# A graph transformer layer on one core: edge lists on another queue, an early root table, zero products ahead, and a padded table of expert rows

### Which function is being tuned?

```python
edge_index = jnp.stack([src, dst])
xn = _layernorm(x)
# graph part: K = 4 heads of R = 16
ZU = jnp.einsum('nd,kdr->knr', xn, U)
zs, zd = ZU[:, src, :], ZU[:, dst, :]
logits = (zs * zd).sum(-1) / 4
exp_l = jnp.exp(logits - segment_max(logits, dst)[:, dst])
alpha = exp_l / (segment_sum(exp_l, dst)[:, dst] + 1e-16)
agg = segment_sum(alpha[..., None] * zs, dst)
# then products with U and Dmat, and a relu
x = x + gnn(xn, agg) + linear_attention_and_mlp(xn)
# experts: the best 2 of 8 for each node
t = _layernorm(x)
probs = softmax(t @ router_w.T); rw, re = top_k(probs, 2); rw = rw / rw.sum(-1)
x = x + t + sum_e combine[:, e] * (gelu(t @ w1[e] + b1[e]) @ w2[e] + b2[e])
```

### What does the change do?

The loads of the two edge lists move from ScalarE's queue to SyncE's, behind the loads of x. The three small loads of the neighbours' edges go to SyncE behind the stores of the zu table, and VectorE's wait for them stands later. ScalarE runs one root on a tile of ones before the first real one. TensorE multiplies a tile of zeros by itself 90 times before its first wait for data, into a bank that nothing reads at that time. The table of expert rows has 128 partitions' worth of rows for each choice instead of 125; two small stores zero the rest, and each group is loaded back in one transfer of 128 partitions instead of two of 112 and 13.

```diff
--- before.py
+++ after.py
@@ -48,6 +48,7 @@
 HCH = EP // HCE
 
 
+WARM = 90
 KV_FIRST = 5
 STEPS = 12
 STEP_FILL, STEP_PRODUCT, STEP_LOGIT, STEP_MAX, STEP_WEIGHT, STEP_SCAN, STEP_END = 0, 4, 5, 6, 7, 8, 11
@@ -103,6 +104,7 @@
 ST = (TOP * N + X * 127) // 128
 PIECE = 10
 ZERO_AT, ZERO = 2056, EP
+YN = 128 * T
 ZEROS = EP * KR // ZERO
 RING = 4
 
@@ -121,7 +123,7 @@
         zu_dram = nc.dram_tensor("zu_table", (N, KR), F32).ap()
         zd_dram = nc.dram_tensor("zd_rows", (ROWS, KR), F32).ap()
         xn2_dram = nc.dram_tensor("xn2_table", (N, D), F32).ap()
-        y_dram = nc.dram_tensor("expert_rows", (TOP * N, D), F32).ap()
+        y_dram = nc.dram_tensor("expert_rows", (TOP * YN, D), F32).ap()
         st_dram = nc.dram_tensor("edge_states", (ROWS, SW), F32).ap()
 
 
@@ -169,8 +171,8 @@
         y_ring = zd_buf[:, X * 2 * D:X * 2 * D + RING * D].rearrange("p (s f) -> p s f", f=D)
         xT_flat = xT[:, :, :].rearrange("p c n -> p (c n)")
         back = [b.rearrange("p (k t f) -> p k t f", k=TOP, f=D)
-                for b in [edge_flat[0:P, g * TOP * GT * D:(g + 1) * TOP * GT * D] for g in range(G - 1)]
-                + [xT_flat[0:P, 0:TOP * GT * D]]]
+                for b in [edge_flat[:, g * TOP * GT * D:(g + 1) * TOP * GT * D] for g in range(G - 1)]
+                + [xT_flat[:, 0:TOP * GT * D]]]
 
         xT_bf = xT_flat.bitcast(BF16)
         hot_lane = [xT_bf[0:P, n * PIECE * 128:(n + 1) * PIECE * 128].rearrange("p (m b) -> p m b", b=128) for n in range(2)]
@@ -320,10 +322,10 @@
 
         x_in = [sem(f"x_in{g}") for g in range(G)]
         dst_in, src_in, near_in = sem("dst_in"), sem("src_in"), sem("near_in")
-        near_clear = sem("near_clear")
+        near_clear, warm_ready = sem("near_clear"), sem("warm_ready")
         u_in, gnn_in, mix_in, moe_in = sem("u_in"), sem("gnn_in"), sem("mix_in"), sem("moe_in")
         const_pool, const_ready = sem("const_pool"), sem("const_ready")
-        zero_ready, zero_stored = sem("zero_ready"), sem("zero_stored")
+        zero_ready, zero_stored, pad_stored = sem("zero_ready"), sem("zero_stored"), sem("pad_stored")
         vch, pch = sem("vector_chain"), sem("pool_chain")
         stat_ready, root_ready = sem("stat_ready"), sem("root_ready")
         xn_ready, xn_turned, xT_ready = sem("xn_ready"), sem("xn_turned"), sem("xT_ready")
@@ -428,13 +430,25 @@
             for g in range(G):
                 for a, b in PARTS:
                     sp.dma_start(acc[a:b, g * GT:(g + 1) * GT, :], x_v[a:b, g * GT:(g + 1) * GT, :]).then_inc(x_in[g], 16)
+            sp.wait_ge(near_clear, 7)
+            for a, b in EDGE_PARTS:
+                sp.dma_start(dst_i[a:b, :], dst_v[a:b, :]).then_inc(dst_in, 16)
+            sp.dma_start(dst_i[FULL:Q, 0:REST], dst_rest).then_inc(dst_in, 16)
+            for a, b in EDGE_PARTS:
+                sp.dma_start(src_i[a:b, :], src_v[a:b, :]).then_inc(src_in, 16)
+            sp.dma_start(src_i[FULL:Q, 0:REST], src_rest).then_inc(src_in, 16)
             for g in range(G):
                 sp.wait_ge(zu_ready, (g * GT + GT - 1) // 2 + 1)
                 for a, b in PARTS:
                     sp.dma_start(zu_v[a:b, g * GT:(g + 1) * GT, :], zu_sb[a:b, g * GT:(g + 1) * GT, :]).then_inc(zu_stored, 16)
+            sp.dma_start(prev_last[1:Q, :], dst_v[:, EP - 1:EP], allow_slow_non_contiguous=True).then_inc(near_in, 16)
+            sp.dma_start(next_first[0:FULL - 1, :], dst_v[1:FULL, 0:1], allow_slow_non_contiguous=True).then_inc(near_in, 16)
+            sp.dma_start(next_first[FULL - 1:FULL, :], dst_rest[:, 0:1]).then_inc(near_in, 16)
             sp.wait_ge(zero_ready, 1)
             zeros = hbuf[0:Q, ZERO_AT:ZERO_AT + ZERO].rearrange("p (a f) -> p a f", a=1)
             sp.dma_start(zd_v.rearrange("p (a f) -> p a f", f=ZERO), zeros.to_broadcast([Q, ZEROS, ZERO])).then_inc(zero_stored, 16)
+            for k in range(TOP):
+                sp.dma_start(y_v[P:128, k, :, :], zeros[0:128 - P, :, 0:D].to_broadcast([128 - P, T, D])).then_inc(pad_stored, 16)
             sp.wait_ge(bias_split, 1)
             for n in range(3):
                 sp.dma_start(bias3[n:n + 1, :], bias_parts[:, n, :]).then_inc(bias_in, 16)
@@ -472,9 +486,9 @@
 
             for s in range(RING):
                 sp.wait_ge(y_out[s], 16 * (ST // RING))
+            sp.wait_ge(pad_stored, 16 * TOP)
             for g in range(G):
-                for a, b in PARTS:
-                    sp.dma_start(back[g][a:b], y_v[a:b, :, g * GT:(g + 1) * GT, :]).then_inc(back_in[g], 16)
+                sp.dma_start(back[g], y_v[:, :, g * GT:(g + 1) * GT, :]).then_inc(back_in[g], 16)
             for g in range(G):
                 sp.wait_ge(acc_step, T + (g + 1) * GT * TOP)
                 for a, b in PARTS:
@@ -574,7 +588,7 @@
                     pool.wait_ge(y_ready, o + 1)
                     gp.indirect_dma_start(
                         out=y_dram, out_offset=bass.IndirectOffsetOnAxis(ap=out_row[:, o:o + 1], axis=0),
-                        in_=y_ring[:, o % RING, :], in_offset=None, bounds_check=TOP * N - 1, oob_is_err=False).then_inc(y_out[o % RING], 16)
+                        in_=y_ring[:, o % RING, :], in_offset=None, bounds_check=TOP * YN - 1, oob_is_err=False).then_inc(y_out[o % RING], 16)
 
 
         @block.scalar
@@ -599,16 +613,8 @@
             for h in range(2):
                 act.dma_start(U_sb[:, h, :].rearrange("p (k r) -> p k r", r=R),
                               U[:, h * 128:(h + 1) * 128, :].rearrange("k p r -> p k r")).then_inc(u_in, 16)
-            act.wait_ge(near_clear, 7)
-            for a, b in EDGE_PARTS:
-                act.dma_start(dst_i[a:b, :], dst_v[a:b, :]).then_inc(dst_in, 16)
-            act.dma_start(dst_i[FULL:Q, 0:REST], dst_rest).then_inc(dst_in, 16)
-            for a, b in EDGE_PARTS:
-                act.dma_start(src_i[a:b, :], src_v[a:b, :]).then_inc(src_in, 16)
-            act.dma_start(src_i[FULL:Q, 0:REST], src_rest).then_inc(src_in, 16)
-            act.dma_start(prev_last[1:Q, :], dst_v[:, EP - 1:EP], allow_slow_non_contiguous=True).then_inc(near_in, 16)
-            act.dma_start(next_first[0:FULL - 1, :], dst_v[1:FULL, 0:1], allow_slow_non_contiguous=True).then_inc(near_in, 16)
-            act.dma_start(next_first[FULL - 1:FULL, :], dst_rest[:, 0:1]).then_inc(near_in, 16)
+            act.wait_ge(warm_ready, 2)
+            sc.activation(fixl[:, 0, :], fixl[:, 1, :], ACT.Sqrt)
             layernorm_roots(0)
             for q in range(NP):
                 n = PAIRS[q][0] // GT + 1
@@ -798,6 +804,9 @@
         def _(pe):
             mm = nc.tensor.matmul
             tr = nc.tensor.transpose
+            pe.wait_ge(warm_ready, 1)
+            for n in range(WARM):
+                mm(bank[7][0:P, 0:P], zero_b[:, :], zero_b[:, :], start=True, stop=True)
             pe.wait_ge(const_pool, 2)
             pe.wait_ge(u_in, 32)
 
@@ -1090,6 +1099,8 @@
                 link(v.reciprocal(rstd[:, g * GT:(g + 1) * GT, :], sd[:, g * GT:(g + 1) * GT, :]))
 
 
+            v.memset(zero_b[:], 0.0).then_inc(warm_ready, 1)
+            v.memset(fixl[:, 0:2, :], 1.0).then_inc(warm_ready, 1)
             dve.wait_ge(x_in[0], PART_INC)
             layernorm_stats(0, 0)
             for g in range(G):
@@ -1112,7 +1123,6 @@
             dve.wait_ge(const_pool, 7)
             link(v.memset(ones[:], 1.0), False)
             link(v.memset(shift[:], -0.05), False)
-            link(v.memset(zero_b[:], 0.0), False)
             link(v.tensor_copy(iota_f[:], iota_i[:]), False)
             link(v.tensor_copy(rank8[:, 0, :], rank8_i[:]), False)
             link(v.tensor_copy(part_row[:], part_row_i[:]), False)
@@ -1125,7 +1135,6 @@
                 link(v.tensor_copy(eye2[:, c, c * 128:(c + 1) * 128], ident[:, :]), c == 1)
             v.memset(KVT[:], 0.0).then_inc(const_ready, 1)
             dve.wait_ge(dst_in, EDGE_INC)
-            dve.wait_ge(near_in, 48)
             link(v.tensor_copy(dst_f[:], dst_i[:]))
             link(v.tensor_scalar(quo_i[:], dst_f[:], 1.0 / T, -(T - 1) / 2.0 / T, ALU.mult, ALU.add))
             link(v.tensor_copy(quo_f[:], quo_i[:]))
@@ -1146,6 +1155,7 @@
                 v.tensor_tensor(oh_t[c % 2], rem_b[:, c * HCE:(c + 1) * HCE, :].to_broadcast([Q, HCE, T]),
                                 iota_psum[0:Q, 0:T].rearrange("p (a b) -> p a b", a=1).to_broadcast([Q, HCE, T]), ALU.is_equal).then_inc(hot_ready, 1)
 
+            dve.wait_ge(near_in, 48)
             link(v.tensor_copy(edge_f[:, 0:1], prev_last[:]), False)
             link(v.tensor_copy(edge_f[:, 1:2], next_first[:]))
             cont_in, cont_out, whole, joins, pos, tmp = (cont[:, n:n + 1] for n in range(6))
@@ -1550,7 +1560,7 @@
             link(v.scalar_tensor_tensor(slot_v[:], slot_i, float(T), slot_v[:], ALU.mult, ALU.add))
             link(v.tensor_tensor(slot_v[:], slot_v[:], slot_c[:], ALU.add))
             link(v.tensor_scalar(in_row[:], slot_v[:], -1.0, 0.0, ALU.add, ALU.max), False)
```

(6 more changed lines are left out.)

### What did one profiled run look like?

The page is one execution under the profiler, slowest core; times in us unless marked ns, Lnnn a source line. Parts: engine busy times, 40 slices in busy tenths (PEclk is TensorE's granted clock), DMA queues, the critical chain, the costliest instruction groups (busy, mean ns, idle before and its releaser), DMA issues.

```text
span 936.3 us, 8822 instructions
## 1 busy us (share of the span) xinstructions
PE 516.8 (55%) x2319; PEld 360.0 (38%) x2320; DVE 617.7 (66%) x1663; ACT 204.9 (22%) x460; POOL 575.7 (61%) x607
## 2 busy tenths in 40 slices
PE   1937766647850475737710483204993388888810
PEld 1927752223320234323400241203783276666610
DVE  3699964698972894779902997992776833333336
ACT  1304001131111210240102102000346243333300
POOL 1067777777777777777777777705600667777710
PEclk9955555765765575555555556556885599999965
DMA  6189210414411414122411441121280023233368
GB/s 158 24 300 380 57 25 23 145 27 143 153 33 27 144 27 159 26 82 90 158 26 27 139 158 28 27 120 25 48 311 28 23 85 96 91 98 97 93 162 257
DMA packets 45891, 96.38 MB, mean 103 GB/s; under 512 B 16739, under 2 KB 30110, under 8 KB 44449
## 3 DMA queue, kind: packets, MB, share of 16 engines
q1 hardware_dynamic: 21135, 64.65, 19.9%
q0 software_dynamic: 20384, 29.24, 12.7%
q10 hardware_dynamic: 4338, 2.12, 0.9%
HBM read 52.56 MB, written 44.36 MB: 104 GB/s over the span
## 4 chain that ended last, share of the span: by engine, by line
POOL 49%; issue 20%; PE 11%; DVE 10%; DMA 7%; ACTq 2%; ACT 1%; SPq 0%; POOLq 0%; DVEq 0%
POOL edge_buf L513 39%; POOL expert_rows L575 5%; DVE edge_buf L1356 3%; DMA xT<-expert_rows 3%; POOL xn_grad L563 3%; POOL zd_rows L528 2%; DMA xn_grad<-xn_table,in_row 2%; PE bank L807 2%; PE bank L977 2%; PE bank L816 2%; PE bank L946 2%; PE bank L992 1%; ACTq L610 1%; PE bank L1041 1%; DVE xT L1529 1%
## 5 line engine op out<-in xcount | busy, mean ns | idle before, releaser
L513 POOL DMA_INDIRECT edge_buf<-zu_table,src_i x416 | 393.8, 947 | 126.8 <-issue 126.8
L889 PE MATMUL bank<-wkv,xT 128*125 128x512 f32 x100 | 79.8, 943 | 84.8 <-DVE hbuf L1246 83.6
L932 PE MATMUL bank<-w_sb,hbuf 128*125 128x256 f32 x100 | 45.2, 598 | 85.0 <-DVE acc L1263 85.0
L1329 DVE TENSOR_TENSOR zd_buf<-bank,edge_buf 128x512 f32<-128x512 f32 (+1 forms) x54 | 33.7, 667 | 84.6 <-DMA edge_buf<-zu_table,src_i 82.7
L1356 DVE TENSOR_TENSOR_SCAN edge_buf<-bank,s_last,edge_buf 128x84 f32<-128x84 f32 (+2 forms) x340 | 85.4, 334 | 0.1
L1567 DVE TENSOR_TENSOR zd_buf<-bank,hbuf 128x256 f32<-128x256 f32 x56 | 23.8, 425 | 79.6 <-PE bank L1051 79.6
L1314 DVE TENSOR_TENSOR_SCAN zd_buf<-bank,z_last,zd_buf 128x84 f32<-128x84 f32 (+1 forms) x256 | 73.3, 367 | 0.0
L575 POOL DMA_INDIRECT expert_rows<-zd_buf,out_row x56 | 57.0, 1018 | 24.0 <-issue 14.8
L563 POOL DMA_INDIRECT xn_grad<-xn_table,in_row x56 | 55.1, 985 | 21.3 <-issue 16.1
L889 PEld LDWEIGHTS bank<-wkv,xT 128*125 128x125 f32 x100 | 25.0, 276 | 109.2 <-DVE hbuf L1246 84.9
L932 PEld LDWEIGHTS bank<-w_sb,hbuf 128*125 128x125 f32 x100 | 26.7, 291 | 95.1 <-DVE acc L1263 87.9
(11 more groups left out here) (343 smaller groups left out, 1059.4 us busy)
## 6 DMA issues: line engine op xcount, KB each, us to landing
zd_rows<-hbuf SPq DMA_DIRECT2D x1, 13312.0 KB, 48.6
edge_states<-edge_buf SPq DMA_DIRECT2D x4, 3024.0 KB, 9.4
zd_buf<-zd_rows SPq DMA_DIRECT2D x4, 2688.0 KB, 9.6
edge_buf<-zu_table,src_i POOLq DMA_INDIRECT x416, 2.4
edge_buf<-expert_rows SPq DMA_DIRECT2D x4, 1120.0 KB
acc<-in_x SPq DMA_DIRECT2D x5, 560.0 KB
xn_table<-edge_buf SPq DMA_DIRECT2D x5, 560.0 KB
out<-acc SPq DMA_DIRECT2D x5, 560.0 KB
```

What stands on the lines that cost most here:

```text
L513: gp.indirect_dma_start(out=slot[c % 2][:, j, 0:KR], out_offset=None, in_=zu_dram, in_offset=bass.IndirectOffsetOnAxis(ap=src_i[:, AT[c] + ...
L889: mm(bank[t % 2][0:P, :], xT[:, c, t * P:(t + 1) * P], wkv[:, c, :], start=c == 0, stop=False)
L932: mm(y_psum, hT[:, g % 2, m, u * P:(u + 1) * P], w2_sb[:, m, :], start=m == 0, stop=False)
```

### What were the times without the change?

| what | value |
|---|---|
| time, median of 3 | 935.78 us (933.02 to 942.44) |
| the profiled execution's own time | 938.54 us |
| its span | 936.3 us |
| busy: PE, DVE, ACT, POOL | 516.8, 617.7, 204.9, 575.7 us |
| gathers of the zu table (L513) | 416, mean 947 ns; 39% of the span in the chain |
| chain of waits, by engine | POOL 49%, issue 20%, PE 11%, DVE 10%, DMA 7% |
| store of the zeroed rows | issued at 49.2 us, 48.6 us to landing |

### What was predicted before the run?

The prediction took GpSimd's row gathers to bound the kernel's middle, leaving gains in the first 50 us and a little in the last 40. It summed 935.8 - 15.5 - 0.5 = 919.8 us, 80% between 911 and 930.

### What happened to the run time?

The kernel now needs 1.5% less time.

The changed kernel takes 926.06 us (median of 4, 919.31 to 928.09) against 938.99 us for the kernel before (median of 4): a ratio of 0.9846, 95% interval 0.9802 to 0.989. It is faster by about 1.5%. (The 935.78 us ahead is the median of the first three of those four runs of before, so the gain measured is 12.9 us and not 9.7.) The profiled execution took 928.09 us with a span of 925.9 us, 10.4 us less than before's 936.3.

What follows compares the result with a forecast made beforehand.

Steps and rivals of the forecast that it cites:

- head: First 50 us, before the row gathers: worth 16 to 17 us, or 8 to 12 with a late clock; 15.5 taken.
- tail: Last 40 us, loading groups back: one 128-partition load moves 2.4% more bytes with fewer issues, 0.5 us off, no more.
- The start of the first stage: ScalarE's first reciprocal, at 19.68 us, would follow the second group's variances at about 11.8: 7.9 us off.
- The clock: TensorE in the first stage: zero products raise its clock before x arrives; pairs at 1.25 us, last table copy near 31 to 32.
- a clock that rises late: Case for TensorE in the first stage: the head is then worth 8 to 12 us instead of 16 to 17.
- The rival by which the ninety products take 0.2 us each and run to 19 us: TensorE's clock falls again and moved column loads push the zero store past the scatter's start: about 942 us; no separate chance.
- The column loads on SyncE: Moved loads may hold SyncE for 12 us, but the zero store behind them has some 35 us of room.

### Why was the prediction right on the sum and wrong in two of its terms?

The prediction said 919.8 us, 911 to 930; the median was 926.06. The direction and the range held, the shares did not. That the sum came within 6.3 us is luck: a head put 9 us too high was offset by a tail put 6.5 to 8 us too low. Part of the rest is the base, 935.8 where the four runs of before have 938.99.

- **The start of the first stage: right.** It was said that the first reciprocal, at 19.68 us before, would follow the second group's variances at about 11.8 us once ScalarE's queue no longer issued a column load of 11.88 us ahead of its first root. It came at 12.04, and the first real product at 13.05 instead of 20.78. With the edge loads alone put back on ScalarE's queue, that product started at 20.95 us and the kernel took 931.64 us, 5.6 above the changed one. The move of the queue is what made the head shorter. The early root table, whose load takes 1.28 us, was not put back by itself; in the changed kernel ScalarE's first root ran at 9.00 us, 3 us ahead of the reciprocal, so by this estimate the load would have fitted there and the table gained nothing.
- **The clock: the step that failed.** It was said that the zero products would bring the clock up before x was there, so that tile pairs cost 1.25 us and the last copy of the table came at 31 to 32 us instead of 48.3. They did bring it up (54 ns for a product instead of 109), but they ended at 8.15 us, TensorE idled for 4.9 us, and the clock was down when the stage began (granted 0.50 from 11.5 us). The copy came at 44.75 us. Without any zero products it came at 43.97, and the kernel took 924.69 us, the same within the spread. The price for a clock that rises late, 8 to 12 us, was too high as well: in the profile it did not rise in the stage at all (granted 0.50 from 12 to 45 us), and the first gather came 3.4 us sooner. The rival by which the ninety products take 0.2 us each and run to 19 us did not come either: they took 109 ns each at the low clock. The head was put at 15.5 us; with only the head changed the kernel gained 0.69% (0.4 to 1.0%), about 6.5 us.
- **Whether the clock rises inside the stage varies with the execution.** With 90 zero products ahead of the same stage the first gather started at 48.33, 48.07, 39.59 and 37.35 us in four profiles. That swing of 11 us is larger than the head's mean gain, and the prediction took the moment of the rise as settled by the kernel. What decides it was not found.
- **The tail: the term most wrongly sized.** It was put at 0.5 us, since the DMA engines were about full and the padded load moves 2.4% more bytes. It gave 8.3 us: one transfer of 128 partitions ran at 416 GB/s, two of 112 and 13 at 229, both with the engines full. With only the tail put back the kernel took 933.03 us, 7.0 more. With the padded table kept and each load cut at 112 of 128 partitions they moved 240 GB/s, cut in halves 216. Why the cut loads are slow was not found: the stores of the output, cut at 112 and 13 too, moved 415 GB/s in the changed kernel.
- **The column loads on SyncE: harmless, for another reason than given.** They were said to hold SyncE for up to 12 us, with room to spare. The one that took 11.88 us to issue on ScalarE's queue, while x was loading, took 0.82 us on SyncE behind the table's stores. The scatter into the zeroed rows started at 127.4 us instead of 131.3, so it found them in time, as was said.

The main cause, stated outright: the kernel is faster by two shares of about the same size. The single 128-partition load of each group shortens the tail by about 8 us (416 against 229 GB/s), and ScalarE's freed queue starts the first stage 7.7 us sooner; the whole head is worth 6.5 us on the mean, and the queue alone 5.6. With the tail put back the ratio to the kernel before is 0.9931, and with the edge loads put back it is 0.9931 too; 0.9931 x 0.9931 = 0.9862 lies close to the 0.9846 of the whole change. The zero products gave nothing that could be measured.

### What carries over to other kernels?

When the DMA engines are full, look at the GB/s beside the busy share. If the rate is half of what the same kernel reaches elsewhere, cut the load another way and measure: here, padding a table from 125 to 128 partitions so that one load spans them all took 8 us off the tail for 2.4% more bytes. Look too for a queue whose issues sit ahead of an engine's own first work. Zero products that ended 4.9 us before the real work gained nothing here, and when they ran up to it the clock still fell 5 us into the stage (at 19.3 us, for some 3 us); take several profiles before you price such a step.

### What did the runs show of the hardware?

- The rate of a load into SBUF by its cut, with the engines full (busy share 1.02): 128 partitions at once 416 GB/s, 112 and 16 240, 112 and 13 229 to 243, 64 and 64 216. While x, cut at 112 and 13 as well, and the edge lists were loading, the kernel before moved 247 GB/s at the same busy share; other cuts of x were not tried. Stores out of SBUF cut at 112 and 13 moved 415 GB/s.
- TensorE's granted clock fell from 1.00 to 0.50 at 11.4 us, 3.3 us after the end of the zero products (8.15), and then stayed at 0.50 for 31 us of a stage in which the engine was busy with small turns and products, wholly so from 20 to 40 us. In four other profiles of that stage the clock rose (eight products in 0.82 to 0.91 us instead of 1.58) 7 to 23 us after the stage's start: 7.5 with the tail as before, 10 with the halves and with the queue back, 22.5 in the kernel before. With 185 zero products it was up at the start, down from 19.3 us and up again from 22.6. In the profiles without zero products and with the cut at 112 and 16 it did not rise.
- One column load of 4-byte elements took 11.88 us to issue on one queue and 0.82 us on another, at another time. Which of the two made the difference was not tried. With the edge loads back on ScalarE's queue, at 6.00 us, it took 11.88 us again.
